# Graph network, dense layer 3: rows of z loaded in blocks of 32 features and transposed by VectorE

**Trace summary.** How to read it: one execution, slowest core, us unless ns; L and a number is a source line. 1 busy time by engine, 2 the same in 40 slices (tenths; PEclk the granted TensorE clock), 3 DMA queues, 4 the chain that set the end, 5 groups by cost and what they waited for, 6 DMA issues and landing times.

```text
span 2560.0 us, 46154 instructions
## 1 busy us (share of the span) xinstructions
PE 2312.9 (90%) x13171; PEld 1676.7 (65%) x13171; DVE 1186.3 (46%) x4439; ACT 1273.1 (50%) x2880; POOL 1225.8 (48%) x1194
## 2 busy tenths in 40 slices
PE   6989969999997979999998897999999999977774
PEld 6989935555556974555554895766666666667763
DVE  5766623333333552333332553444444444468875
ACT  2333336666662325666665332444444444468884
POOL 6877577711115877752111777761111101067672
PEclk9999979999998988999999997999999999999998
DMA  7999838877778856887776884676666666666585
GB/s 239 321 305 346 305 130 288 296 259 254 260 249 259 264 162 231 289 282 257 254 258 234 275 265 133 230 240 200 213 205 202 209 196 211 193 201 195 176 269 163
DMA packets 363938, 609.35 MB, mean 238 GB/s; under 512 B 54443, under 2 KB 94606, under 8 KB 363690
## 3 DMA queue, kind: packets, MB, share of 16 engines
q1 hardware_dynamic: 326058, 534.29, 63.3%
q0 software_dynamic: 37632, 72.11, 9.4%
HBM read 328.73 MB, written 282.50 MB: 239 GB/s over the span
## 4 chain that ended last, share of the span: by engine, by line
PE 64%; POOL 10%; issue 7%; DVE 7%; DMA 5%; ACT 4%; SPq 2%; POOLq 0%; DVEq 0%; ACTq 0%
PE ps L984 19%; PE ps L978 18%; PE ps L1003 8%; PE ps L970 5%; PE ps L901 5%; POOL got L454 4%; POOL hd L484 4%; PE ps L992 3%; DMA z<-z_rows 3%; PE ps L946 2%; POOL z_rows L492 1%; PE ps L1057 1%; PE ps L1068 1%; DVE ystat L814 1%; ACT ystd L1161 1%
## 5 line engine op out<-in xcount | busy, mean ns | idle before, releaser
L484 POOL DMA_INDIRECT hd<-z_rows,dst_i x294 | 294.0, 1000 | 977.3 <-DMA z_rows<-z_new 895.2
L978 PE MATMUL ps<-zT,w 128*128 128x512 f32 x1176 | 562.0, 601 | 4.3 <-ACT zT L1122 4.3
L984 PE MATMUL ps<-vT,w 128*128 128x512 f32 x1176 | 553.3, 593 | 0.0
L1133 ACT ACTIVATE vT<-ps,bn_bias,bn_scale 128x512 f32<-128x512 f32 x588 | 457.2, 778 | 55.5 <-PE ps L978 16.8
L724 DVE COPY row<-ps 128x512 f32<-128x512 f32 x196 | 135.5, 692 | 626.4 <-PE ps L992 617.5
L978 PEld LDWEIGHTS ps<-zT,w 128*128 128x128 f32 x1176 | 225.4, 192 | 287.7 <-issue 280.9
L492 POOL DMA_INDIRECT z_rows<-hd,put_i x294 | 287.6, 978 | 112.3 <-issue 81.7
L901 PE MATMUL ps<-xg 128*128 128x128 f32 (+1 forms) x2352 | 317.7, 280 | 22.4 <-DMA xg<-h_rows 22.4
L901 PEld LDWEIGHTS ps<-xg 128*128 128x128 f32 (+1 forms) x2352 | 293.5, 197 | 23.3 <-DMA xg<-h_rows 23.3
L984 PEld LDWEIGHTS ps<-vT,w 128*128 128x128 f32 x1176 | 200.7, 191 | 140.5 <-issue 140.5
L970 PEld LDWEIGHTS ps<-ident,z 128*128 128x128 f32 x1176 | 146.7, 143 | 215.9 <-issue 125.2
(11 more groups left out here) (160 smaller groups left out, 3809.8 us busy)
## 6 DMA issues: line engine op xcount, KB each, us to landing
z<-z_rows SPq DMA_DIRECT2D x392, 256.0 KB
z_rows<-z_new SPq DMA_DIRECT2D x344, 256.0 KB
h_cols<-hT SPq DMA_DIRECT2D x196, 256.0 KB, 2.7
h_rows<-row SPq DMA_DIRECT2D x196, 256.0 KB, 2.9
xg<-h_rows SPq DMA_DIRECT2D x196, 256.0 KB, 3.4
got<-h_cols SPq DMA_DIRECT2D x98, 256.0 KB, 2.7
ea<-h_cols SPq DMA_DIRECT2D x98, 256.0 KB, 3.2
xg<-y_rows SPq DMA_DIRECT2D x98, 256.0 KB, 4.1
```

The source lines that it names most:

```text
L484: pool.indirect_dma_start(hd[:, t, :], None, rows, bass.IndirectOffsetOnAxis(dst_i[:, t:t + 1], 0), bounds_check=rows.shape[0] - 1, oob_is ...
L978: pe.matmul((psU0, psU1)[c][:, :], w1[:, c * D:(c + 1) * D], zT[n % 2][:, :], start=True, stop=True).then_inc(u_up, 1)
L984: last = pe.matmul(psH[:, :], w2[:, c, :], vT[n % 2][:, c, :], start=c == 0, stop=c == 1)
L1133: act.activation(vT[n % 2][:, c, :], (psU0, psU1)[c][:, :], ACT.Relu, bias=bn_bias[:, c:c + 1], scale=bn_scale[:, c:c + 1]).then_inc(v_up, 1)
```

**Old kernel.**

| what | value |
|---|---|
| time, median of 3 runs | 2565.02 us (2560.18 to 2568.65) |
| the profiled execution's own time | 2561.86 us |
| its span | 2560.0 us |
| TensorE busy | 2312.9 us (90%) |
| ScalarE busy | 1273.1 us (50%) |
| VectorE busy | 1186.3 us (46%) |
| GpSimd busy | 1225.8 us (48%) |
| granted TensorE clock, mean | 0.968 |
| DMA, mean over the span | 238 GB/s |

**Reference program.**

```python
z = (1.0 + eps[l]) * h + agg
u = z @ W1[l] + b1[l]
mu = u.mean(axis=0)
var = u.var(axis=0)
u = gamma[l] * (u - mu) * jax.lax.rsqrt(var + BN_EPS) + beta[l]
u = jax.nn.relu(u)
h = jax.nn.relu(u @ W2[l] + b2[l])
h_list.append(h)
...
rep = jnp.concatenate(h_list, axis=1)
return rep @ lin_w + lin_b
```

**Modification.** In layer 3 the load of a group of z becomes four loads of 32 features each: partition 32b + c receives, for 16 consecutive rows from row 16c on, the features 32b to 32b + 31, in pieces of 128 B. VectorE then transposes the tile in 32x32 blocks straight into the column buffer `zT` (rows of the output written with a step of four elements), four groups ahead of its other work. TensorE's transposes of z and ScalarE's copies are gone in this layer; layers 1 and 2 are as they were.

```diff
+    Z_blocks = Z.rearrange("g p (r q a) -> g q (p r) a", r=R, a=32)
...
-                if n >= ZS:
-                    sp.wait_ge(z_T, n - ZS + 1)
-                sp.dma_start(z[q][:, :], Z[g]).then_inc(z_in[q], 16)
+                if l == LAYERS - 1:
+                    if g >= ZS:
+                        sp.wait_ge(block_T, g - ZS + 1)
+                    else:
+                        sp.wait_ge(z_T, n - ZS + 1)
+                    for b in range(4):
+                        sp.dma_start(z[q][32 * b:32 * (b + 1), :].rearrange("c (b a) -> c b a", a=32),
+                                     Z_blocks[g, b].rearrange("(c b) a -> c b a", c=32)).then_inc(z_in[q], 16)
...
+            def transpose_blocks(g):
+
+                n = (LAYERS - 1) * GROUPS + g
+                q = n % ZS
+                before = 16 * len(range(q, n - g, ZS))
+                dve.wait_ge(z_in[q], before + 64 * len(range(q, n + 1, ZS)) - 4 * before)
+                if g >= 2:
+                    dve.wait_ge(u_up, 2 * (n - 1))
+                else:
+                    dve.wait_ge(u_up, 2 * (n - g))
+                dve.transpose(zT[n % 2][:, :].rearrange("p (l c h) -> p h l c", l=4, c=32), z[q][:, :]).then_inc(block_T, 1)
...
+                    for g in range(4):
+                        transpose_blocks(g)
                     for i in range(GROUPS + 1):
+                        if i + 4 < GROUPS:
+                            transpose_blocks(i + 4)
...
             def up(n):
-                pe.wait_ge(zT_up, n + 1)
+                if n < GROUPS * (LAYERS - 1):
+                    pe.wait_ge(zT_up, n + 1)
+                else:
+                    pe.wait_ge(block_T, n - GROUPS * (LAYERS - 1) + 1)
...
-                transpose_z(n)
+                if l < LAYERS - 1:
+                    transpose_z(n)
...
-                    if i + 1 < GROUPS:
+                    if l < LAYERS - 1 and i + 1 < GROUPS:
                         copy_zT(n + i + 1)
```

More of the change, by code:

```diff
@@ L220, in gnn_kernel @@
         bn_step = sem("bn_step"); bn_var_up = sem("bn_var_up"); bn_std_up = sem("bn_std_up"); bn_up = sem("bn_up")
-        z_in = sems("z_in", ZS); z_T = sem("z_T"); zT_up = sem("zT_up"); u_up = sem("u_up"); v_up = sem("v_up")
+        z_in = sems("z_in", ZS); z_T = sem("z_T"); block_T = sem("block_T"); zT_up = sem("zT_up"); u_up = sem("u_up"); v_up = sem("v_up")
         h_mm = sem("h_mm"); hT_up = sem("hT_up"); hT_stored = sems("hT_stored"); h_rows = sem("h_rows"); h_sum_up = sem("h_sum_up")
@@ L319, in load_z @@
                         plain(sp)
-                if n >= ZS:
-                    sp.wait_ge(z_T, n - ZS + 1)
-                sp.dma_start(z[q][:, :], Z[g]).then_inc(z_in[q], 16)
+                if l == LAYERS - 1:
[7 more added lines that the diff above has]
+                else:
+                    if n >= ZS:
+                        sp.wait_ge(z_T, n - ZS + 1)
+                    sp.dma_start(z[q][:, :], Z[g]).then_inc(z_in[q], 16)
             def store_hT(l, g):
@@ L353, in load_x2 @@
                 else:
-                    sp.wait_ge(z_T, GROUPS * LAYERS)
+                    sp.wait_ge(block_T, GROUPS)
                 sp.wait_ge(z_stored[g % 2], 16 * (PAIRS * (LAYERS - 1) + g // 2 + 1))
@@ L1048, in convolve @@
                     pe.wait_ge(centred, 1)
-                    pe.wait_ge(zT_up, GROUPS * LAYERS)
+                    pe.wait_ge(zT_up, GROUPS * (LAYERS - 1))
                     pe.wait_ge(hT_up, GROUPS * LAYERS)
@@ L1174, in _ @@
                 n = l * GROUPS
-                copy_zT(n)
+                if l < LAYERS - 1:
+                    copy_zT(n)
                 act.wait_ge(bn_up, l + 1)
```

**After the run.** The kernel now needs 7.0% more time.

The kernel with the change takes 2746.18 us, median of 4 runs (2740.0 to 2749.05), against 2566.4 us before: a ratio of 1.0701, interval 1.0675 to 1.0728. It is 180 us slower.

A forecast was written before the change was run, and what follows sets the result against it. DMA was to bound layer 3's dense stretch: 4.9 us for z's load plus 3.4 for the other four makes 8.3 us a group, 1.8 us more, 175 us over 98 groups: 2740 us, range 2525 to 2920.

The forecast's parts named there:

- TensorE was the bound before, and the transposes were 0.44 us of 6.56: Layer 3's dense stretch: TensorE runs without a gap; removing z's transposes leaves 6.12 us a group, saving 43 us.
- What binds next is DMA: Layer 3's dense stretch: z's 128 B runs at 38 ns bring DMA to 8.3 us a group, above TensorE's 6.12.
- It runs four groups ahead, so it should not bind: VectorE in layer 3: about 3.0 us a group plus a transpose pass, even at 1.5 us, stays below 6.12 us.
- The way to the other side: Short runs at 20 ns or less: DMA under 6.0 us a group, TensorE stays the bound, 2522 us; chance of faster 0.22.

**Why the time was right and the mechanism wrong.**

The change costs 180 us because z's load, VectorE's transpose, the add behind it and the loads behind that add became one circle of waits, which takes 8.6 us and moves on by one group a turn; TensorE needs only 6.12 us a group. Before, a turn of that circle moved on by two groups and was seldom what held the kernel. This is shown: with the transposes three groups ahead instead of four, and nothing else changed, the kernel took 2536.18 us; with SyncE issuing z's load ahead of the linear layer's loads, and nothing else changed, 2508.02 us; with the change as it was, 2746.18; before the change, 2566.4.

- **The time.** The prediction was 2740 us, within 2525 to 2920; measured were 2746.18. The group was put at 8.3 us and took 8.6. This agreement is a coincidence: a price for short runs that was three times too high stood where a circle of waits was missing, as the next points show.
- **TensorE was the bound before, and the transposes were 0.44 us of 6.56.** Right in the main: with z's load issued first, TensorE ran 6.12 us a group without a gap. That its chain was without a gap before held for the 16 us that were read; between 1700 and 2200 us 11.2% of the chain was z's landing. The saving foreseen was 43 us; the kernel with z's load issued first is 58 us faster than before. Some 7 us of the rest are gaps of TensorE from 1600 to 2200 us before (mostly in waits for z) that no longer occur; the remainder was not traced.
- **"What binds next is DMA", at an estimated 38 ns a run and 4.9 us a load of z.** This term failed. By an estimate from DMA shares, a run of 128 B took about 13 ns and the load of z 1.71 us, near the bottom of the 12 to 42 ns that the packet counts had allowed. With it DMA needs 5.1 us a group and not 8.3, less than TensorE's 6.12. DMA was 59% busy in the slow stretch, and carried the same short runs at 84% busy and 224 GB/s once z's load was issued first. That a run costs more than its bytes agrees with the Trainium skill, page "DMA: Bandwidth & Descriptors", section "Why small descriptors are slow (HBM only)", which names a fixed overhead for each packet and for each descriptor: 13 ns here, where bytes alone would give 7.
- **"It runs four groups ahead, so it should not bind", of VectorE.** This is the step that failed in the reasoning. VectorE's busy time was fine (a transpose took 1.08 us, under the 1.5 allowed, and the engine was 44% busy). But its instructions run one behind the other: in one turn it sat idle 4.30 us until z had landed, transposed from 1906.76 us, and only at 1907.75 us came to the add that stands behind. A transpose placed four groups ahead holds up that add, and the add is what lets SyncE go on to load the next z. Being early was the fault: with three groups ahead a turn moves on by two groups again, and the kernel took 2536.18 us.
- **The way to the other side.** It said that with runs of 20 ns or less TensorE stays the bound at 2522 us. The condition held and the outcome did not, since only DMA's throughput had been asked and not its latency within the order of waits. It is what happens once the circle is cut: with z's load issued first the kernel took 2508.02 us.
- **What the short runs do.** With z loaded by four loads in 2 KB runs, and all waits kept, the kernel took 2674.14 us. So 72 of the 180 us come from short runs, as longer issue and landing within the circle, and 108 us remain without them. How much of these is due to issuing four loads in place of one is open.

The granted clock also fell in the slow stretch, to a mean of 0.93, with short spells at the lower level of 1.2 GHz (0.52 from 1899.7 to 1903.2 us, after TensorE had been busy for 2.24 of the 4.5 us before 1899.5) between stretches at 2.4 GHz. TensorE was idle in between, as a result of the circle: the chain of waits there holds no work of TensorE, and the clock was 1.00 in the stretch with either cut.

**What to carry to other kernels.**

Before work moves to another in-order engine, draw what waits for what over several steps: for each load, which step's work releases its issue, and which step's work then waits for it. If the new work stands ahead of what releases the next load, working further ahead makes the circle tighter, not looser, and free throughput on every engine does not help. When a stretch slows while no engine and no DMA share is full, look in the chain of waits for a sequence that repeats once a step and cut it at its cheapest place, here by changing the order of two calls.

**What was not expected of the hardware.**

- Runs of 128 B from HBM cost only twice what the same bytes cost in 2 KB runs: the load of z took an estimated 1.71 us of 16 engines against 0.86, worked out from DMA shares of 0.84 and 0.70.
- It was their latency that counted: in the two slow kernels, from 1900 to 1945 us, an issue on SyncE's queue took 0.55 to 0.73 us in place of 0.32 to 0.43, for four loads a group, and the landing of the last of them 2.4 to 3.2 us in place of 1.9 to 2.9.
- The transpose of 128x512 float32 on VectorE, writing with a step of four elements, took 1084 ns where the add over the same shape took 658:

```profile
L750 DVE STREAM_TRANSPOSE zT<-z 128x512 f32<-128x512 f32 x23 | 24.9, 1084 | 111.8 <-DMA z<-z_rows 111.8
...
L762 DVE TENSOR_TENSOR row<-ps,xg 128x512 f32<-128x512 f32 x24 | 15.8, 658 | 0.0
```
